# One layer of block attention and routed feed-forward: in each pair of groups the second layer's matmuls, or the attends, go in front of the chunk scores

## The chip, the cores and the metric

The kernel runs on one core of a Trainium2 chip. The metric is the time on the device in microseconds (us). The kernel before takes 1277.58 us (median of 3 runs, 1277.31 to 1277.77). The names used below: TensorE (PE, with PEld for its weight loads), VectorE (DVE), ScalarE (ACT), GpSimd (POOL), and SyncE (SP), which only issues transfers.

## What is computed

For each of 16 batches of 512 tokens with 128 features:

```python
xn = layernorm(x)
out = x + attention(xn) + ffn(xn)
# attention: 16 heads of 8; blocks of 64 tokens. Block 0 attends to all 8 blocks,
#   block n > 0 to blocks n-1, n, n+1; softmax, times V, times Wo, plus bias
# ffn: h = xn @ Wm + bm, cut into 8 heads of 16; each (token, head) gets a softmax over
#   16 experts, of which the best 2 are kept with their weights;
#   gelu(h @ W1[e] + b1[e]) @ W2[e] + b2[e], 64 hidden units per expert; times Wo
```

The kernel computes all 16 experts and multiplies each result by its gate, which is 0 for those that were not chosen. The matrices of 16 and 8 features are split into sums of bf16 parts and stacked, so that one bf16 matmul gives an fp32-like product.

## The kernel before, in words

The kernel is written engine by engine, each with its own program and with semaphores between them. Each engine runs its instructions strictly in the written order: nothing is rescheduled. A round of the outer loop is one batch: a softmax phase (`softmax_phase`) for batch b and then a gelu phase (`gelu_phase`) in which TensorE works on three batches at once. There are 16 gelu phases: the first has no attention of a batch before it to finish, the last has no next batch to prepare, and the 14 between have all the parts named here.

The gelu phase has 16 pairs of groups, pair i being groups 2i and 2i+1. The pieces of a pair on TensorE are:

- `hidden(gi)` (line 916): two bf16 matmuls of 512 columns, the first layer of 4 experts, into one half of the ring of PSUM banks. ScalarE reads that half with the gelu (line 564) and frees it.
- `score_chunks(i)` (line 896): 8 or 12 pairs of small bf16 matmuls on 64x64 tiles, raw scores of which only the row maxima are wanted. They fill two PSUM banks, `s_bank` and `c_bank`. VectorE takes the maxima of the one and then of the other (`take_max`, line 697).
- `second(i - 2)` (line 927): four fp32 matmuls of 512 columns, the second layer, into `u_bank` or `g_bank`. VectorE multiplies them by the gates (`gate_half`, line 719). It starts at pair 2.
- `attend(1, ...)` (line 965): in pairs 0, 1 and 2, probabilities times values for half of the heads of the batch before, into `g_bank`.
- behind both groups, a piece that uses `s_bank` or `c_bank` once more, in pairs 0 and 2 to 9, and 15. In `c_bank`: turning the attention result (pair 0, line 980; pair 4, line 989), the output projection (pair 5, lines 996 and 997) and the projections t, q, k of the next batch (pairs 7, 8, 9, line 852). In `s_bank`: the values (pair 2, line 881), the other turn (pair 3, line 980), the turned input of the next batch (pair 6, line 847), the turned maxima (pairs 8 and 15, lines 906 and 908), and the logits (line 862). Each is read out by VectorE or ScalarE before the bank is used again. In this text such a piece is called the extra piece of its pair.

`claim(free, use, name)` makes TensorE wait until the use of a bank ahead of `name` has been read out. `score_chunks` claims both banks, an extra piece claims its own, `second` claims `u_bank` or `g_bank` and waits for the gelu of its two groups.

VectorE's order in pair i is the maxima of `s_bank`, the maxima of `c_bank`, `gate_half(i - 2)`, and then the read-out of the extra piece.

Of the kernel before, what the change touches and what calls it, by code (L numbers as in the profile page):

```python
# [53 lines left out]
def key_range(i):  # L54

    if i == 0:
        return 0, N
    return BZ * (i - 1), BZ * min(i + 2, NBK)
# [30 lines left out]
def uses_of_gelu(with_out, early):  # L89

    s, c, u, g = [], [], [], []
    for i in range(PAIRS):
        s.append(("ch", 2 * i))
        c.append(("ch", 2 * i + 1))
        if with_out and i == 0:
            g.append("att1")
        if i >= LAG:
            (u, g)[(i - LAG) % 2].append(("sec", i - LAG))
        if with_out and i == TURN_O0:
            c.append("o0")  # L100
        if i == VALUES:
            s.append("values")
        if with_out and i == TURN_O1:
            s.append("o1")
        if with_out and i == TURN_BACK:
            c.append("back")
        if with_out and i == OUT:
            c.append("out")
        if early and i == TURN_XN:
            s.append("xn")  # L110
        if early and i == PROJ_T:
            c.append("t")
        if early and i == PROJ_Q:
            c.append("q")
        if early and i == PROJ_K:
            c.append("k")
        if i == MAX0:
            s.append("max0")
        if i == MAX1:
            s.append("max1")  # L120
        if early and i == LOGITS:
            s.append("logits")
    return s, c, u, g
# [58 lines left out]
def program(nc, x, first, weights, rows, biases, w1b1, minus_d, zeros_d, out):  # L182
    with ExitStack() as ctx:
# [648 lines left out]
        def _(pe):  # L832
# [6 lines left out]
            def claim(free, use, name):  # L839

                wait(pe, free, use.before(name))
# [12 lines left out]
            def project_t():  # L854
                pe.wait_ge(s_free, s_use.full("xn"))
                project(wm_sb, "t")
# [28 lines left out]
            def score_chunks(i, p):  # L885

                g = i // 2
                claim(s_free, s_use, ("ch", 2 * i))
                claim(c_free, c_use, ("ch", 2 * i + 1))
                for pieces in CHUNK_PIECES[i % 2]:  # L890
                    for crossed, (qb, k0, width, col) in enumerate(pieces):
                        lo = key_range(qb)[0] + k0
                        for ab in range(2):
                            rows = slice(HALF * ab, HALF * (ab + 1))
                            half = ab ^ crossed
                            ins = mm((s_bank, c_bank)[crossed][HALF * half:HALF * (half + 1), col:col + width],  # L896
                                     q_st[p][rows, g, qb * BZ:(qb + 1) * BZ], k_st[p][rows, g, lo:lo + width],
                                     start=True, stop=True)
                        if crossed == 0 and pieces is CHUNK_PIECES[i % 2][-1]:
                            ins.then_inc(s_full, 1)  # L900
                ins.then_inc(c_full, 1)
# [10 lines left out]
            def hidden(gi, p):  # L912
                h = HEAD_ORDER[gi // 4]
                for a in range(2):
                    t = 2 * (gi % 4) + a
                    ins = mm(ring[:, gi % 2, a, :], w1_st[:, t * P:(t + 1) * P], t_st[p][:, h, :], start=True, stop=True)  # L916
                ins.then_inc(ring_full, 1)

            def second(n):

                bank, full, free, use = ((u_bank, u_full, u_free, u_use), (g_bank, g_full, g_free, g_use))[n % 2]
                claim(free, use, ("sec", n))
                pe.wait_ge(hid_ready, hid_s.at(2 * n + 2))
                for a in range(4):
                    t = 4 * (n % 2) + a
                    slot = (2 * n + a // 2) % G_RING
                    ins = mm(bank[32 * a:32 * (a + 1), :], w2_sb[:, t, :], hid[:, slot, a % 2, :], start=True, stop=True)  # L927
                ins.then_inc(full, 1)
# [25 lines left out]
            def attend(grp, ms):  # L954

                bank, full, free, use = ((u_bank, u_full, u_free, u_use), (g_bank, g_full, g_free, g_use))[grp]
                if 0 in ms:
                    claim(free, use, f"att{grp}")
                for m in ms:
                    for lo, width in query_runs(m):  # L960
                        n = next(k for k in range(2) if m in [a for a, _ in UNITS[k]])
                        col = dict(UNITS[n])[m] + n * UNIT_WIDTH[0]
                        off = 0 if lo == 0 else BZ
                        for q in range(4):
                            ins = mm(bank[32 * q:32 * (q + 1), lo:lo + width], v_dg[:, V_ORDER.index(m), 4 * grp + q, :],  # L965
                                     prob_half[grp][:, q, col + off:col + off + width],
                                     start=(m == 0), stop=(m == NBK - 1), skip_group_check=True)
                if NBK - 1 in ms:
                    ins.then_inc(full, 1)

            def turn_o(grp):

                bank, full, free, use = ((c_bank, c_full, c_free, c_use), (s_bank, s_full, s_free, s_use))[grp]
                claim(free, use, f"o{grp}")
                if grp == 0:
                    pe.wait_ge(u_free, att0_free[0])
                else:
                    pe.wait_ge(g_free, g_use.full("att1"))
                for j in range(NT):
                    ins = nc.tensor.transpose(bank[:, j * P:(j + 1) * P], o_sb[:, grp, j * P:(j + 1) * P], ident[:, :])  # L980
                ins.then_inc(full, 1)
# [3 lines left out]
            def turn_back():  # L985
                pe.wait_ge(s_free, s_use.full("o1"))
                claim(c_free, c_use, "back")
                for j in range(NT):
                    ins = nc.tensor.transpose(c_bank[:, j * P:(j + 1) * P], o_tok[:, j, :], ident[:, :])
                ins.then_inc(c_full, 1)  # L990
# [38 lines left out]
            def gelu_phase(p, with_out, early):  # L1029
                for use, order in zip(banks, uses_of_gelu(with_out, early)):  # L1030
                    use.phase(order)
                pe.wait_ge(t_in, t_in_s.up(16 * NTERM))
                for i in range(PAIRS):
                    for gi in (2 * i, 2 * i + 1):
                        if gi >= 2:
                            pe.wait_ge(hid_ready, hid_s.at(gi - 1))
                        elif with_out:
                            pe.wait_ge(prob_ready, prob_s.at(gi - 1))
                        hidden(gi, p)
                        if gi == 0:  # L1040
                            pe.wait_ge(q_in, q_in_s.up(16 * (NTERM + 2)))
                            pe.wait_ge(k_in, k_in_s.up(16 * NTERM))
                        if gi % 2 == 0:
                            score_chunks(i, p)
                            if with_out and i in ATTEND_AT:
                                attend(1, ATTEND_AT[i])
                            if i >= LAG:
                                second(i - LAG)
                    if with_out and i == TURN_O0:
                        turn_o(0)  # L1050
                    if i == VALUES:
                        values()
                    if with_out and i == TURN_O1:
                        turn_o(1)
                    if with_out and i == TURN_BACK:
                        turn_back()
                    if with_out and i == OUT:
                        project_out()
                    if early and i == TURN_XN:
                        turn_xn()  # L1060
                    if early and i == PROJ_T:
                        project_t()
                    if early and i == PROJ_Q:
                        project(wq_sb, "q")
                    if early and i == PROJ_K:
                        project(wk_sb, "k")
                    if i == MAX0:
                        turn_max(0)
                    if i == MAX1:
                        turn_max(1)  # L1070
                    if early and i == LOGITS:
                        logits()
# [90 lines left out]
```

## Time and profile before

| | |
|---|---|
| median of 3 runs | 1277.58 us |
| the profiled execution | 1277.36 us |
| its span in the profile | 1275.3 us, so 2.1 us lie around it |
| PE busy | 1046.0 us, 82% |
| DVE busy | 899.6 us, 71% |
| ACT busy | 808.1 us, 63% |
| POOL busy | 431.4 us, 34% |
| chain that ended last, by engine | PE 63%, DVE 25%, ACT 6% |

A row of the timeline gives the start and the length in us, then engine, line, operation and operands. In brackets stands how long the engine had been idle before it and what ended that. Matmuls overlap, so the length of a group is a little more than the distance to the start of the next one. All the times in the text that are written T, or counted from T, start at the first matmul of a pair's chunk scores.

### The profile page before, as it was taken

The numbers are of one execution on the slowest core, as the hardware profiler recorded it, in microseconds if no ns is written. First come the engines' busy times: TensorE is split into PE (matmuls) and PEld (weight loads), VectorE is DVE, ScalarE is ACT, GpSimd is POOL, SyncE is SP. The second block draws the span as 40 slices with busy tenths as digits, with TensorE's granted clock in tenths as the row PEclk, the third lists the DMA queues.
The fourth block names the chain that finished last, engine by engine and source line by source line (L and its number), as shares of the span: only waits on it lengthen the run. The fifth ranks groups of instructions, "written<-read, shape, count | busy, mean of one in ns | idle before, by whom it ended". The sixth has DMA issues, their size and how long they took to land.

```text
span 1275.3 us, 34950 instructions
## 1 busy us (share of the span) xinstructions
PE 1046.0 (82%) x14880; PEld 467.2 (37%) x14880; DVE 899.6 (71%) x1760; ACT 808.1 (63%) x882; POOL 431.4 (34%) x411
## 2 busy tenths in 40 slices
PE   2597888878788797888878788887888888788896
PEld 1124334343333434334343343434334343343434
DVE  8777676676776766777676777767777676766771
ACT  1377575766757566584765767567584665757674
POOL 4361341615216061251614316051251614316120
PEclk9999999999899998999989999899998999999998
DMA  1863547435374543547434474544546435464430
GB/s 53 163 114 75 106 87 150 87 74 100 70 144 87 110 94 67 119 87 141 95 70 97 74 149 87 106 79 81 123 88 133 93 65 109 76 142 87 87 66 11
DMA packets 114147, 122.56 MB, mean 96 GB/s; under 512 B 19053, under 2 KB 80877, under 8 KB 113886
## 3 DMA queue, kind: packets, MB, share of 16 engines
q1 hardware_dynamic: 113994, 120.33, 48.4%
q8 instruction: 119, 1.95, 0.6%
q14 instruction: 34, 0.28, 0.1%
HBM read 10.24 MB, written 4.19 MB: 11 GB/s over the span
## 4 chain that ended last, share of the span: by engine, by line
PE 63%; DVE 25%; ACT 6%; issue 3%; SPq 1%; POOL 0%; DMA 0%; ACTq 0%; DVEq 0%
PE ring L916 15%; PE g_bank L927 10%; PE u_bank L927 9%; PE s_bank L896 7%; PE g_bank L965 4%; ACT arena L548 3%; PE c_bank L852 2%; PE ring L949 2%; DVE gates L661 2%; DVE v_dg L686 2%; ACT arena L564 2%; DVE top L660 2%; PE u_bank L965 2%; PE c_bank L996 1%; DVE gate_two L668 1%
## 5 line engine op out<-in xcount | busy, mean ns | idle before, releaser
L564 ACT ACTIVATE arena<-ring 128x1024 f32<-128x1024 f32 x512 | 509.0, 1022 | 313.7 <-PE ring L916 312.8
L464 POOL TENSOR_TENSOR gated<-gated 128x512 f32<-128x512 f32 x128 | 162.4, 1269 | 788.7 <-DVE gated L719 785.5
L916 PE MATMUL ring<-t_st,w_st 99*128 99x512 bf16 x1024 | 296.7, 388 | 0.0
L548 ACT ACTIVATE arena<-ring 128x1024 f32<-128x1024 f32 (+1 forms) x256 | 217.7, 925 | 107.0 <-PE ring L949 107.0
L697 DVE TENSOR_REDUCE mx<-s_bank 128x1 f32<-128x512 f32 (+1 forms) x256 | 160.0, 625 | 141.5 <-PE s_bank L896 140.8
L896 PE MATMUL s_bank<-k_st,q_st 64*64 64x192 bf16 (+1 forms) x1280 | 98.1, 247 | 86.1 <-DVE v_dg L686 17.5
L916 PEld LDWEIGHTS ring<-t_st,w_st 99*128 99x128 bf16 x1024 | 74.6, 98 | 251.1 <-ACT arena L564 190.8
L697 DVE TENSOR_REDUCE mx<-c_bank 128x2 f32<-128x384 f32 (+1 forms) x384 | 165.4, 458 | 0.0
L927 PE MATMUL u_bank<-arena,weights 128*32 128x512 f32 x1024 | 136.9, 607 | 0.0
L927 PE MATMUL g_bank<-arena,weights 128*32 128x512 f32 x1024 | 136.4, 605 | 0.0
L719 DVE SCALAR_TENSOR_TENSOR gated<-u_bank,first,gated 128x512 f32<-128x512 f32 x128 | 95.2, 744 | 49.7 <-PE u_bank L927 49.6
L949 PE MATMUL ring<-q_st,k_st 64*64 64x64 bf16 (+2 forms) x4096 | 100.1, 224 | 31.8 <-ACT arena L548 31.6
L896 PEld LDWEIGHTS s_bank<-k_st,q_st 64*64 64x64 bf16 x1280 | 48.3, 105 | 206.2 <-issue 129.5
L719 DVE SCALAR_TENSOR_TENSOR gated<-g_bank,first,gated 128x512 f32<-128x512 f32 x128 | 96.0, 750 | 20.7 <-PE g_bank L927 19.8
L949 PEld LDWEIGHTS ring<-q_st,k_st 64*64 64x64 bf16 x4096 | 71.0, 113 | 99.7 <-ACT arena L548 74.2
L896 PE MATMUL c_bank<-k_st,q_st 64*64 64x192 bf16 (+1 forms) x1280 | 98.0, 248 | 0.0
L872 PE MATMUL s_bank<-first,gate_two 128*128 128x128 f32 x64 | 17.8, 434 | 61.9 <-DVE gate_two L668 50.4
L965 PE MATMUL u_bank<-arena,v_dg 128*32 128x64 f32 (+3 forms) x1664 | 68.4, 307 | 0.0
L965 PE MATMUL g_bank<-arena,v_dg 128*32 128x64 f32 (+3 forms) x1664 | 58.4, 283 | 0.3 <-ACT arena L548 0.3
L896 PEld LDWEIGHTS c_bank<-k_st,q_st 64*64 64x64 bf16 x1280 | 46.1, 105 | 0.0
L965 PEld LDWEIGHTS u_bank<-arena,v_dg 128*32 128x32 f32 x1664 | 38.5, 121 | 13.5 <-issue 2.6
L965 PEld LDWEIGHTS g_bank<-arena,v_dg 128*32 128x32 f32 x1664 | 36.8, 109 | 10.7 <-ACT arena L548 0.6
(107 smaller groups left out, 1255.8 us busy)
## 6 DMA issues: line engine op xcount, KB each, us to landing
gated<-gates SPq DMA_DIRECT2D x256, 256.0 KB, 5.4
t_st<-t_parts SPq DMA_DIRECT2D x96, 128.0 KB, 4.8
q_st<-q_parts SPq DMA_DIRECT2D x96, 128.0 KB
k_st<-k_parts SPq DMA_DIRECT2D x96, 128.0 KB, 2.9
xt<-in_x SPq DMA_DIRECT2D x16, 256.0 KB, 3.6
y<-in_x SPq DMA_DIRECT2D x16, 256.0 KB, 3.2
out<-y SPq DMA_DIRECT2D x16, 256.0 KB, 3.1
q_st<-m_parts SPq DMA_DIRECT2D x192, 4.0 KB, 1.7
```

The lines of the kernel that those rows point to most:

```text
L464: nc.gpsimd.tensor_tensor(gated[:, 2 * j, :], gated[:, 2 * j, :], gated[:, 2 * j + 1, :], ALU.add).then_inc(halves_added, 1)
L548: nc.scalar.activation(prob_half[g // 4][:, g % 4, at:at + UNIT_WIDTH[n]], src, ACT.Exp).then_inc(prob_ready, 1)
L564: nc.scalar.activation(hid[:, gi % G_RING, :, :], ring[:, gi % 2, :, :], ACT.Gelu).then_inc(hid_ready, 1)
L660: link(nc.vector.tensor_reduce(per_head(2 + n, False), by_expert(c1), AX.X, ALU.max))
L661: link(nc.vector.tensor_tensor(by_expert(one), by_expert(c1), per_head(2 + n), ALU.is_equal))
L697: ins = nc.vector.tensor_reduce(mx[g // 4][k % 2][:, at:at + n], bank[:, col:col + n * width].rearrange("p (n w) -> p n w", n=n), AX.X, AL ...
L719: nc.vector.scalar_tensor_tensor(gated[:, n, :], bank[:, :], b2col[:, n % 2:n % 2 + 1], gated[:, n, :], ALU.add, ALU.mult).then_inc(free, 1)
L896: ins = mm((s_bank, c_bank)[crossed][HALF * half:HALF * (half + 1), col:col + width], q_st[p][rows, g, qb * BZ:(qb + 1) * BZ], k_st[p][row ...
L916: ins = mm(ring[:, gi % 2, a, :], w1_st[:, t * P:(t + 1) * P], t_st[p][:, h, :], start=True, stop=True)
L927: ins = mm(bank[32 * a:32 * (a + 1), :], w2_sb[:, t, :], hid[:, slot, a % 2, :], start=True, stop=True)
L949: ins = mm(ring[HALF * half:HALF * (half + 1), n, bank, c0:c0 + width], k_st[p][rows, g, m * BZ:(m + 1) * BZ], q_st[p][rows, g, lo:lo + wi ...
L965: ins = mm(bank[32 * q:32 * (q + 1), lo:lo + width], v_dg[:, V_ORDER.index(m), 4 * grp + q, :], prob_half[grp][:, q, col + off:col + off + ...
```

## The change

Three blocks of `gelu_phase` on TensorE change places. Behind `hidden(2i)`, `score_chunks(i)` stood ahead of `attend` and `second(i - 2)`; now it stands behind them. Nothing else is edited, on this or another engine, and no matmul is added or removed.

```diff
                         if gi % 2 == 0:
-                            score_chunks(i, p)
                             if with_out and i in ATTEND_AT:
                                 attend(1, ATTEND_AT[i])
                             if i >= LAG:
                                 second(i - LAG)
+                            score_chunks(i, p)
```

On TensorE, pair 4 of a full gelu phase, from the hidden group 8 to the scores of pair 5. Before:

```order
L916 MATMUL ring<-t_st,w_st 128x512 x2
L896 MATMUL s_bank<-k_st,q_st 64x192 x2
L896 MATMUL c_bank<-k_st,q_st 64x192 x2
L896 MATMUL s_bank<-k_st,q_st 64x192 x2
L896 MATMUL c_bank<-k_st,q_st 64x192 x2
L896 MATMUL s_bank<-k_st,q_st 64x128 x2
L896 MATMUL c_bank<-k_st,q_st 64x128 x2
L927 MATMUL u_bank<-arena,weights 32x512 x4
L916 MATMUL ring<-t_st,w_st 128x512 x2
L989 MATMUL c_bank<-first,o_tok 128x128 x4
L916 MATMUL ring<-t_st,w_st 128x512 x2
L896 MATMUL s_bank<-k_st,q_st 64x192 x2
```

And the same stretch now:

```order
L916 MATMUL ring<-t_st,w_st 128x512 x2
L927 MATMUL u_bank<-arena,weights 32x512 x4
L896 MATMUL s_bank<-k_st,q_st 64x192 x2
L896 MATMUL c_bank<-k_st,q_st 64x192 x2
L896 MATMUL s_bank<-k_st,q_st 64x192 x2
L896 MATMUL c_bank<-k_st,q_st 64x192 x2
L896 MATMUL s_bank<-k_st,q_st 64x128 x2
L896 MATMUL c_bank<-k_st,q_st 64x128 x2
L916 MATMUL ring<-t_st,w_st 128x512 x2
L989 MATMUL c_bank<-first,o_tok 128x128 x4
L916 MATMUL ring<-t_st,w_st 128x512 x2
L927 MATMUL g_bank<-arena,weights 32x512 x4
```

Between the scores and the extra piece in `c_bank` there stood the second layer and a hidden group, and now only the hidden group. Between the extra piece and the next scores there stood a hidden group, and now a hidden group and the second layer.

At the head of a full gelu phase the first attend moves in the same way, from behind the scores of pair 0 to ahead of them:

```order
-L896 MATMUL s_bank<-k_st,q_st 64x128 x2
-L896 MATMUL c_bank<-k_st,q_st 64x128 x2
 L965 MATMUL g_bank<-arena,v_dg 32x128 x4
 L965 MATMUL g_bank<-arena,v_dg 32x192 x4
 L965 MATMUL g_bank<-arena,v_dg 32x256 x4
+L896 MATMUL s_bank<-k_st,q_st 64x192 x2
+L896 MATMUL c_bank<-k_st,q_st 64x192 x2
```

## Rows read from the trace of the kernel before

**Rows 1.** Page, costliest groups: busy, mean ns | idle before, what ended it.
```profile
L896 PE MATMUL s_bank<-k_st,q_st 64*64 64x192 bf16 (+1 forms) x1280 | 98.1, 247 | 86.1 <-DVE v_dg L686 17.5
```
**Rows 2.** Timeline, TensorE and VectorE, pair 4 of one round: start, length.
```profile
211.87 0.27 PE L896 MATMUL s_bank<-k_st,q_st 64*64 64x192 bf16 x2 [0.48 <-DVE o_tok L734]
...
212.22 1.06 PE L927 MATMUL u_bank<-arena,weights 128*32 128x512 f32 x8
212.32 0.69 DVE L697 TENSOR_REDUCE mx<-s_bank 128x1 f32<-128x512 f32 x1 [0.51 <-PE s_bank L896]
212.93 0.74 DVE L697 TENSOR_REDUCE mx<-c_bank 128x2 f32<-128x384 f32 x2
...
213.22 0.60 PE L916 MATMUL ring<-t_st,w_st 99*128 99x512 bf16 x2
213.59 0.74 DVE L719 SCALAR_TENSOR_TENSOR gated<-u_bank,first,gated 128x512 f32<-128x512 f32 x1
213.79 0.42 PEld L989 LDWEIGHTS c_bank<-first,o_tok 128*128 128x128 f32 x4 [0.47 <-issue]
...
214.29 0.60 PE L916 MATMUL ring<-t_st,w_st 99*128 99x512 bf16 x2
214.49 0.69 DVE L740 COPY oT<-c_bank 128x512 f32<-128x512 f32 x1 [0.15 <-PE c_bank L989]
...
215.33 0.27 PE L896 MATMUL s_bank<-k_st,q_st 64*64 64x192 bf16 x2 [0.44 <-DVE oT L740]
```
**Rows 3.** Timeline of pair 11, which has no extra piece, same round.
```profile
238.16 0.27 PE L896 MATMUL s_bank<-k_st,q_st 64*64 64x192 bf16 x2
...
239.03 0.55 DVE L697 TENSOR_REDUCE mx<-c_bank 128x2 f32<-128x384 f32 x1
...
239.45 1.04 PE L916 MATMUL ring<-t_st,w_st 99*128 99x512 bf16 x4
...
240.42 0.27 PE L896 MATMUL s_bank<-k_st,q_st 64*64 64x192 bf16 x2
```
**Rows 4.** Timeline, first score matmul of pairs 1, 2, 3, 6 to 10.
```profile
200.50 0.27 PE L896 MATMUL s_bank<-k_st,q_st 64*64 64x192 bf16 x2 [0.57 <-DVE o_tok L734]
...
203.20 0.27 PE L896 MATMUL s_bank<-k_st,q_st 64*64 64x192 bf16 x2
...
208.63 0.27 PE L896 MATMUL s_bank<-k_st,q_st 64*64 64x192 bf16 x2 [1.09 <-DVE v_dg L686]
...
220.19 0.27 PE L896 MATMUL s_bank<-k_st,q_st 64*64 64x192 bf16 x2 [0.51 <-DVE y L746]
...
223.74 0.27 PE L896 MATMUL s_bank<-k_st,q_st 64*64 64x192 bf16 x2 [0.73 <-ACT xnT L522]
...
227.43 0.27 PE L896 MATMUL s_bank<-k_st,q_st 64*64 64x192 bf16 x2 [0.50 <-DVE t L628]
...
232.18 0.27 PE L896 MATMUL s_bank<-k_st,q_st 64*64 64x192 bf16 x2 [0.67 <-DVE m_parts L708]
...
235.85 0.27 PE L896 MATMUL s_bank<-k_st,q_st 64*64 64x192 bf16 x2 [0.49 <-ACT k L536]
```
**Rows 5.** Timeline, the three attends of the same round.
```profile
197.32 1.18 PE L965 MATMUL g_bank<-arena,v_dg 128*32 128x128 f32 x24
...
200.79 1.52 PE L965 MATMUL g_bank<-arena,v_dg 128*32 128x64 f32 x48
...
203.55 0.97 PE L965 MATMUL g_bank<-arena,v_dg 128*32 128x64 f32 x32
```
**Rows 6.** Timeline, VectorE's read-out of the values, pair 2.
```profile
207.05 1.53 DVE L686 TENSOR_TENSOR v_dg<-s_bank,rows 64x320 f32<-64x320 f32 x4 [0.17 <-PE s_bank L881]
```
**Rows 7.** Windows: two successive rounds, and pairs 0 to 9 of the first; stretch, length, busy times, granted clock.
```profile
173.69:251.03 77.34, 65.31 (x930) 29.11 (x931) 54.82 (x110) 50.48 (x56) 26.35 (x25) 0.96 0.50 97
251.03:327.34 76.31, 64.28 (x930) 28.84 (x931) 54.80 (x110) 50.41 (x56) 26.34 (x25) 0.98 0.51 99
196.98:235.85 38.87, 33.39 (x385) 14.57 (x385) 26.91 (x63) 22.05 (x25) 10.52 (x10) 1.00 0.57 119
```

## The prediction
> **What bounds the kernel now.** I read the page first: TensorE is the busiest engine and has most of the chain that ended last. Then the costliest groups, for TensorE's idle time: the one large entry inside the gelu phase is ahead of the chunk scores, 86.1 us in all [rows 1]. Then the timeline of one gelu phase, piece by piece. In a pair without an extra piece [rows 3] TensorE does not stop: scores to scores is 240.42 - 238.16 = 2.26 us, all of it matmuls (two hidden groups are 240.42 - 239.45 = 0.97 us). In a pair with an extra piece [rows 2] it stops ahead of the next scores, because they claim the bank that the extra piece filled. The nine stops of a round are 0.57, 1.09, 0.48, 0.44, 0.51, 0.73, 0.50, 0.67 and 0.49 us [rows 2, 4], 5.48 us together.
>
> The change puts matmuls into just these stops. So I looked at what they do where they stand now. Read rows 2 from T = 211.87. The second layer is issued from T+0.35 to T+1.35 (213.22), the hidden group until about T+1.8. Meanwhile VectorE takes the maxima of s_bank until T+1.14 and of c_bank until 212.93 + 0.74 = 213.67, T+1.80; the extra piece needs c_bank and begins its weight load at 213.79, T+1.92. So the second layer is now the cover for the maxima, and it just fits. The bank's own chain is closed: scores, maxima, extra piece, read-out, scores.
>
> **The change, part by part.** All pieces are the same; only their places differ. I follow one full round.
>
> *The c_bank pairs (0, 4, 5, 7, 8, 9).* Between scores and extra piece only the hidden group is left, so TensorE reaches the extra piece at about T+0.35+0.45 = T+0.8 and waits until the maxima of c_bank are out: T+1.80 for the 12-matmul pairs (even i) [rows 2], 239.03 + 0.55 - 238.16 = T+1.42 for the 8-matmul pairs (odd i) [rows 3]. That is a new stop of about 1.0 or 0.6 us. The extra piece starts hardly sooner than now. Behind it stand the hidden group and then the second layer, 1.00 us [rows 2]. The old stop covers of it its own length plus about 0.07 (a hidden group is drawn as 0.60 us but the next piece can begin after 0.53), so 0.93 us less the old stop is added: pair 4, 0.93 - 0.44 = +0.49, less 0.04 for the slightly earlier start, +0.45; pair 8, 0.93 - 0.67 = +0.26; pairs 7 and 9, 0.93 - 0.50 = +0.43 and +0.44, each less about 0.06 that the extra piece gains, +0.37 and +0.38. Pair 5 gains more at the extra piece: there VectorE is late with the maxima by 0.39 us, as it still normalises the next batch, and the longer pair 4 hides that; 0.93 - 0.51 - 0.39 = +0.03. In pair 0 the attend of pair 1 follows the extra piece, 1.52 - 0.07 = 1.45 us [rows 5], so 1.45 - 0.07 - 0.57 = +0.81. Sum +2.30 us.
>
> *The s_bank pairs (2, 3, 6).* s_bank is free 0.66 us before c_bank, T+1.14, so the extra piece starts at T+1.2 instead of behind the second layer at T+1.8: -0.59 in pair 6, then 0.93 - 0.73 = +0.20 for the second layer, -0.39. In pair 2 the read-out decides both times: VectorE has the maxima until T+1.80, the gate product 0.74 and a copy of about 0.6, then the values' 1.53 us [rows 6], which ends at T+4.6 and lets the scores go at T+4.65, against 208.63 - 203.20 = 5.43 now [rows 4]: -0.78. In pair 3 the gate product stands ahead of the read-out in the same way, and I take -0.18. Sum -1.35 us.
>
> *Pair 1 and the head and tail.* The first attend ahead of the first scores pushes them back by 1.18 - 0.07 = +1.11 us [rows 5]. Pair 1 contains the third attend, about 0.8 (0.97 drawn, with the next piece overlapping it), and a second layer, 1.00, in place of the second attend, 1.45: +0.35. At the tail the last second layer has left the way from the scores of pair 15 to the turned maxima; the maxima at T+1.42 and the gate product behind them take its place, and I estimate -0.29. Sum +1.17 us.
>
> *Pairs 10 to 14* have no extra piece; TensorE is full and the order within does not matter: 0. Scores to hidden group, and second layer to scores, are boundaries that the round does not show; I price them as scores to second layer, 0.35, and second layer to hidden group, 1.00 [rows 2].
>
> A full round: 2.30 - 1.35 + 1.17 = +2.12 us. Fourteen of them: +29.7. The first round has no attends or turns: roughly +0.1. The last has pairs 0 to 5 and the tail but not 6, 7 and 9: roughly +1.4. Sum +31 us, from 1277.36 for the profiled execution (1275.3 of span and 2.1 around it) to about 1308.5; that execution lies 0.2 under the median. Everything behind the gelu phase (VectorE's routing, the transfers of the turned maxima) starts later by the same amount as TensorE, so neither hides nor adds anything. POOL's split of k follows the gate product of pair 7, which is read in pair 9, and moves by 2 us too.
>
> **Bounds.** (a) The boundary from a hidden group to the second layer is not in the trace. I take 0.53, as to the scores; to the extra piece of rows 2 it is nearer 0.44. With 0.44, thirteen pairs gain 0.09 each, 16 us in all; I keep 0.53, since both followers are small tiles. The Trainium skill (TensorEngine Tiling (Array Packing), Key Properties) states that changing the tiling mode drains TensorE. By that rule this boundary costs a drain as hidden to scores does, which is the value taken; without it the sum would be the lower one. (b) Upwards, 0.05 us more at a boundary is 9 us in all. (c) Rounds come in two lengths, logits to logits 77.34 and 76.31 us, with a mean granted clock of 0.96 and 0.98 [rows 7]: the longer one spends more time at the lower clock level, 1.2 instead of 2.4 GHz. If half of the 14 rounds are of each kind now, all short would be -7 us and all long +7. I take neither.
>
> **Rivals.**
> *The stops simply fill (faster).* If the banks' maxima were out by the time TensorE arrives, each stop would go but for 0.1 us in pair 2: 5.4 us a round, 75 us in 14, 1202 us. For it speaks that the stops are real and on the chain. Against it: the maxima would have to be out at T+0.8 and not at T+1.42 or T+1.80. It decides for faster as soon as the new stops are shorter by 2.1 us a round, 0.23 us at each of nine.
> *The closed chain alone sets the pace (no change).* If the second layer fitted wholly beside the read-out in the c_bank pairs, their +2.30 would be 0, and a round would be -0.2: 1275 us. For it: in rows 2 the chain has no slack now. Against: from 214.29 the hidden group and the second layer need 1.53 us, until 215.8, and the bank is ready at 215.33.
> *The new stops cost the clock too (much slower).* Ten stops of 0.3 to 1.1 us would lie in a round, most of them longer than today's, and pair 2 keeps one of about 1 us. If the lower level came once more in each round, second layers and hidden groups would take twice as long for some 3 us: half of it is lost, about 1.6 us a round, 22 us more, 1331 us. Against: with the nine stops of today, one of them 1.09 us long [rows 4], the granted clock is 1.00 over pairs 0 to 9 [rows 7]. The Trainium skill (TensorE: Matmul & The Clock Gate, A second HAM failure mode: psum-queue depth-cycling) says that frequent short idles between groups of matmuls can make the clock oscillate; by it this rival would come true.
>
> **How the numbers follow.** The forecast, 1308 us: 0.80, its own range 1291 to 1323 from the bounds. Much slower: 0.07. No change: 0.07. Faster: 0.06. What this measurement can tell from no change is 0.2%, 2.6 us. Slower by more than that 0.88, within it 0.05, faster 0.07 (the no-change case is split, as it lies 2 us under). The range for 8 in 10 leaves out the two cases below and the upper half of the clock case: 1289 to 1324.
>
> **What would show it.** In the changed profile the idle time ahead of the chunk scores [rows 1] falls from 86 to about 20 us, nearly all of it behind the values. In its place TensorE and its weight loads wait for VectorE's maxima (line 697) ahead of lines 980, 989, 996, 852, 847 and 906: about 1.0 us in pairs 0, 4, 8 and 0.6 us in 5, 7, 9, some 90 us in all. Scores to scores becomes about 3.9 us in pair 4 (3.46 now), 3.2 in pair 6 (3.55), 4.05 in pair 9 (3.67), 4.65 in pair 2 (5.43), and still 2.26 in pair 11. If the new waits are there but total under 60 us, the time is nearer no change; if pairs 10 to 14 change their length, a boundary was mispriced; if the granted clock drops inside pairs 3 to 9, the clock rival is right.

## The result, and the profile after

The changed kernel takes 1305.33 us (median of 4 runs, 1304.65 to 1310.13) against 1277.44 us (4 runs, 1272.46 to 1277.77): the ratio is 1.0238, with a 95% interval of 1.0219 to 1.0257 (the ratio of the two medians alone is 1.0218). The forecast was 1308 us, slower, with a range of 1289 to 1324. Every ratio in this text leaves out runs that are more than 1.5% above the fastest of their kernel; only one kernel, named below, has such runs.

The profiled execution took 1305.93 us, with a span of 1303.8 us (1275.3 before). In the costliest groups of the page of the profile the stop has left the chunk scores: 8.0 us of idle time where [rows 1] had 86.1. Columns as there.

```profile
L916 PE MATMUL ring<-t_st,w_st 99*128 99x512 bf16 x1024 | 297.3, 389 | 0.0
...
L896 PE MATMUL s_bank<-k_st,q_st 64*64 64x192 bf16 (+1 forms) x1280 | 98.0, 248 | 8.0 <-DVE v_dg L686 5.5
...
L852 PE MATMUL c_bank<-xnT,weights 128*128 128x512 f32 x64 | 36.7, 656 | 24.4 <-DVE mx L697 23.2
```

The stops stand elsewhere. These are TensorE's waits in the changed kernel: what waited for what, total us, times, longest.

```profile
PE c_bank L852 <- DVE mx L697: 33.2, 45, 0.9
...
PE c_bank L989 <- DVE mx L697: 15.0, 15, 1.0
PE c_bank L980 <- DVE mx L697: 13.6, 15, 0.9
...
PE s_bank L906 <- DVE mx L697: 9.5, 17, 0.6
PE c_bank L996 <- DVE mx L697: 8.6, 15, 0.6
...
PE s_bank L847 <- DVE mx L697: 5.0, 15, 0.3
PE s_bank L881 <- DVE mx L697: 3.8, 16, 0.2
PE g_bank L927 <- DVE o_sb L725: 3.4, 15, 0.2
```

The seven rows that name VectorE's maxima (line 697) add up to 88.7 us. So 78 us of stops ahead of the chunk scores were removed and 89 us ahead of the extra pieces were made. That is 11 us net, and the span grew by 28.5. TensorE waits 5.3 us more ahead of the logits (line 862, 20.1 to 25.4 us) and 3.4 for g_bank, and its busy time grew by 9.5 us (1046.0 to 1055.5). Most of this last term is in the pairs, at full granted clock: from scores 0 to scores 10 of the round shown TensorE is busy for 34.10 us and not 33.39 [rows 7]. A hidden group that had the extra piece right behind it took 0.45 us (pair 6 before, 221.53 to 221.98); with a stop behind it, it is drawn at its full 0.60 or 0.61. Line 697 also enters the chain that ended last, with 10% of the span. The timeline of pair 4 shows one such exchange; it answers to [rows 2].

```profile
214.70 0.27 PE L896 MATMUL s_bank<-k_st,q_st 64*64 64x192 bf16 x2
...
215.05 0.61 PE L916 MATMUL ring<-t_st,w_st 99*128 99x512 bf16 x2
215.15 0.69 DVE L697 TENSOR_REDUCE mx<-s_bank 128x1 f32<-128x512 f32 x1 [0.55 <-PE s_bank L896]
...
215.76 0.74 DVE L697 TENSOR_REDUCE mx<-c_bank 128x2 f32<-128x384 f32 x2
...
216.65 0.63 PE L989 MATMUL c_bank<-first,o_tok 128*128 128x128 f32 x4 [1.00 <-DVE mx L697]
...
217.12 0.60 PE L916 MATMUL ring<-t_st,w_st 99*128 99x512 bf16 x2
...
217.65 1.06 PE L927 MATMUL g_bank<-arena,weights 128*32 128x512 f32 x8
...
218.64 0.27 PE L896 MATMUL s_bank<-k_st,q_st 64*64 64x192 bf16 x2
```

Counted from T = 214.70: the hidden group is issued from T+0.35 and the maxima of c_bank are out at T+1.80, exactly where they were before. TensorE stands for 1.00 us and starts line 989 at T+1.95. The next scores go without any stop, but at T+3.94 and not at T+3.46, since the second layer now lies on the way to them.

The times of all pairs, each the distance between the first score matmuls of two successive pairs, in one round of each kernel (us; the last column is from the scores of pair 15 to the logits):

```
pair            0    1    2    3    4    5    6    7    8    9    10-14   tail
before        3.52 2.70 5.43 3.24 3.46 4.86 3.55 3.69 4.75 3.67   11.44   3.74
after         4.33 3.02 4.55 3.02 3.94 4.89 3.27 4.02 5.01 4.02   11.44   3.64
forecast      4.33 3.05 4.65 3.06 3.91 4.89 3.16 4.06 5.01 4.05   11.44   3.45
```

The forecast row is worked out from the terms of the prediction, added to the row of before. From scores 0 to scores 15 a round grew by 1.21 us and the tail shrank by 0.10. What is left of the round, from the logits to scores 0, has the routing and the first attend in it. Over the 14 full rounds its mean went from 22.76 to 23.67 us, +0.91, where the attend adds 1.11 (line 965 at 198.67, the scores at 199.78); the difference of -0.2 is the clock, told further down. Together 1.21 - 0.10 + 0.91 = 2.02 us a round, 28.2 us in 14 rounds, of 28.5 us in the spans.

### The profile page after: what moved, and what is told of

Same layout as the page of the kernel before. It is cut to its first block, busy times and chain, and to the rows that moved or that the text cites. A ratio compares the mean times of both kernels' runs of the same rounds, so it can differ in the third digit from the quotient of the medians.

```text
span 1303.8 us, 34950 instructions
## 1 busy us (share of the span) xinstructions
PE 1055.5 (81%) x14880; PEld 454.0 (35%) x14880; DVE 888.7 (68%) x1760; ACT 814.8 (62%) x882; POOL 432.7 (33%) x411
## 3 DMA queue, kind: packets, MB, share of 16 engines
q8 instruction: 119, 1.95, 0.6%
## 4 chain that ended last, share of the span: by engine, by line
PE 57%; DVE 34%; issue 5%; ACT 3%; SPq 1%; POOL 0%; DMA 0%; ACTq 0%; DVEq 0%
PE ring L916 12%; DVE mx L697 10%; PE u_bank L927 9%; PE g_bank L927 7%; PE s_bank L896 6%; PE g_bank L965 4%; PE c_bank L852 4%; ACT arena L548 3%; PE ring L949 2%; DVE gates L661 2%; PE u_bank L965 2%; DVE gated L719 2%; DVE v_dg L686 2%; DVE top L660 2%; DVE xn L623 2%
## 5 line engine op out<-in xcount | busy, mean ns | idle before, releaser
L965 PE MATMUL u_bank<-arena,v_dg 128*32 128x64 f32 (+3 forms) x1664 | 73.1, 322 | 0.0
L872 PE MATMUL s_bank<-first,gate_two 128*128 128x128 f32 x64 | 12.0, 316 | 62.9 <-DVE gate_two L668 50.5
L852 PE MATMUL c_bank<-xnT,weights 128*128 128x512 f32 x64 | 36.7, 656 | 24.4 <-DVE mx L697 23.2
```

The costliest lines, as they stand in the source:

```text
L852: mm(c_bank[:, :], weight[:, :], xnT[:, :], start=True, stop=True).then_inc(c_full, 1)
```

## The experiments

All of them are compared with the kernel before on the same chip. Its median there was between 1276.65 and 1276.89 us each time, so the runs can be set beside each other too. The edits are short; `AHEAD` is the set of pairs in which the new order holds, so that before is the empty set and after is `range(16)`.

```diff
+                            if i not in AHEAD:
+                                score_chunks(i, p)
                             if with_out and i in ATTEND_AT:
                                 attend(1, ATTEND_AT[i])
                             if i >= LAG:
                                 second(i - LAG)
-                            score_chunks(i, p)
+                            if i in AHEAD:
+                                score_chunks(i, p)
```

### The change in two parts

First `AHEAD = (0, 1, 2)`.

> One part of the change alone: the attends and the second layer stand ahead of the scores only in pairs 0, 1 and 2; pairs 3 to 15 as in the kernel before. Theory: +1.0 at the head, +0.8 in pair 0, +0.3 in pair 1, and pair 2 gives back about 0.8, since its values start sooner: +1.3 us a round, 1277 + 15 x 1.3 = about 1296 us. Rival (the loss is in the six c_bank pairs after it): under +0.5 us a round, below 1285 us.

Measured: 1299.45 us (1295.29 to 1303.34), ratio 1.0182 (1.0157 to 1.0208). Pairs 0, 1 and 2 take 4.33, 3.02 and 4.55 us, as in the whole change, and the rest are as before: the rival falls. The median is some 3 us over the forecast; the profiled execution, the fastest of the four with 1295.29 us, is not. The mean granted clock of the four goes from 0.973 in that one to 0.956 in the slowest. In the profiled one the way from scores 0 to scores 15 is 1.2 to 1.6 us longer in 6 of the 14 full rounds than in the others, and in such a round the granted clock falls as a stop in front of pair 3 ends, and stays low for most of pair 3. The timeline of the stop, and the windows around it (stretch, length, busy times of PE, PEld, DVE, ACT and POOL, granted clock, DMA):

```profile
205.25 0.60 PE L917 MATMUL ring<-t_st,w_st 99*128 99x512 bf16 x2
207.52 0.37 PE L897 MATMUL s_bank<-k_st,q_st 64*64 64x192 bf16 x2 [1.67 <-DVE v_dg L687]
...
207.99 1.93 PE L928 MATMUL g_bank<-arena,weights 128*32 128x512 f32 x8
```

```profile
204.00:206.00 2.00, 1.69 (x34) 1.13 (x34) 2.00 (x6) 1.09 (x2) 0.00 (x0) 1.00 0.90 163
206.00:207.50 1.50, 0.00 (x0) 0.00 (x0) 1.45 (x5) 0.92 (x1) 0.00 (x0) 0.92 0.81 209
207.50:210.90 3.40, 3.38 (x20) 0.97 (x21) 1.77 (x3) 0.01 (x1) 0.08 (x1) 0.53 0.86 176
```

Here pair 2 is still in the new order and pair 3 in the old one, so the stop behind the values has nothing to fill it and is 1.67 us long. Behind it the second layer takes 1.93 us instead of 1.06, and pair 3 takes 4.68 us instead of 3.24. This is the prediction's clock rival, in a kernel that it was not made for. The same stop stands in the other 8 rounds too, and there the clock does not fall; what decides between them is not shown.

Then `AHEAD = range(3, 16)`.

> The other part alone: the second layer stands ahead of the scores in pairs 3 to 15; pairs 0 to 2 as in the kernel before. Theory: pair 2 costs nothing more, as its stop of 1.09 us takes the second layer, pair 3 gives 0.2 back, pairs 4 to 9 cost 0.45, 0.4, -0.3, 0.3, 0.3 and 0.35 and the tail gives 0.1: +0.9 to +1.3 us a round, about 1293 us. Rival (the stops of pairs 2 to 9 simply fill once the attends are left alone): -4 us a round, below 1225 us.

Measured: 1291.37 us (1290.74 to 1292.86), ratio 1.0121 (1.0106 to 1.0136). Pairs 3 to 9 take 3.02, 3.94, 4.88, 3.28, 4.02, 5.01 and 4.02 us. By their medians the two parts cost 22.6 and 14.6 us alone, 37 us, and 28 us together. By the spans of the profiled executions it is 17.9 and 14.1, 32.1 us, against 28.6. Pair by pair the parts do add up. What does not is the clock. The first part's mean from scores 0 to scores 15 is 51.19 us, and 50.56 in the rounds without the fall, 0.63 us a round; the second part loses 0.07 in pair 0, where some rounds still start at the lower level. Against this the stretch from the logits to scores 0 grew by 0.47 and 0.07 us in the parts and by 0.91 in the whole. That leaves 0.34 us a round, 4.7 us in 14. The rest is that the first part's median lies 4 us over its profiled execution, for which there is no trace.

### One stop alone

`AHEAD = (3,)`: one second layer goes into the longest stop of before.

> The second layer stands ahead of the scores in pair 3 alone, so that it goes into the longest stop of all, the 1.09 us behind the values of pair 2. Theory (what is gained at one end of a bank's chain is lost at the other): the stop takes the second layer at no cost, but in pair 3 the read-out of the turned result on VectorE, behind maxima and gate product, then sets the pace: -0.2 us a round, 3 us in all, 1274 us. Rival (a filled stop is gained): -1.0 us a round, 1262 us.

Measured: 1273.53 us (1272.77 to 1274.02), ratio 0.9972 (0.9960 to 0.9983). Pair 2 keeps 5.43 us with the second layer in its stop, and pair 3 goes from 3.24 to 2.98. A microsecond of matmuls has gone into the stop, and 0.26 us of it shows, since the stop at the end of pair 3, for VectorE's read-out (line 735 here), goes from 0.48 to 0.88 us.

### Is it the maxima?

VectorE reduces only the first 16 columns of each block; these two kernels leave the other columns out of the maxima.

```diff
-bank[:, col:col + n * width].rearrange("p (n w) -> p n w", n=n),
+bank[:, col:col + n * width].rearrange("p (n w) -> p n w", n=n)[:, :, 0:16],
```

> The kernel before, but VectorE reduces only the first 16 columns of each block of scores, so that the maxima of a pair take about 0.5 us instead of 1.35 (most columns are left out of the maxima; the scores themselves are all computed). Theory: little changes, since the second layer covers the maxima: about -0.5 us a round, near 1270 us. Rival (VectorE's load is what bounds the phase): far faster, below 1240 us.

Measured: 1268.7 us (2 runs), ratio 0.9934 (0.9916 to 0.9952).

> The changed kernel with the same short maxima (most columns are left out of them). Both banks are then free at about T+1.0 when TensorE arrives at T+0.8. Theory: now the stops do fill and the change is worth what the first rival of the prediction said: about -4.5 us a round against the kernel before, near 1215 us, and 50 us or more under the kernel before with short maxima. Rival (the loss does not come from waiting for the maxima): the change still costs about 25 us, near 1295 us.

Measured: 1189.64 us (2 runs), ratio 0.9315 (0.9298 to 0.9332). That is 25 us under the expected 1215: from scores 0 to scores 15 a round takes 44.94 us and not 50.31, and the tail 2.90 and not 3.74, where 4.5 us a round were expected in all; the stretch from the logits to scores 0 takes 0.45 us more. In the old order short maxima are worth 8 us, in the new one 116 us. And the change itself, which costs 28 us with the full maxima, gains 79 us with the short ones: the same matmuls in the same two orders. That is the gain of the prediction's first rival, 75 us, under the condition which it named. The change is therefore not bad by its matmuls or by the borders between them; it takes away the cover of a wait. Short maxima also bring VectorE's read-outs forward, so these two runs alone do not tell the wait for the maxima from VectorE's load; the next pair of runs, in which VectorE does the same work in another order, does. With short maxima in the new order, the longest waits of TensorE's matmuls are the three at the routing, in the softmax phase and at the logits, and its waits for the maxima come to 0.2 us in all:

```profile
PE s_bank L873 <- DVE gate_two L669: 50.4, 15, 3.4
PE ring L950 <- ACT arena L549: 31.5, 82, 0.9
PE s_bank L863 <- DVE m_parts L709: 21.7, 15, 1.5
```

### The bank that is waited for first

The whole maxima, but in the c_bank pairs VectorE takes those of c_bank ahead of those of s_bank.

```diff
+C_FIRST = (0, 4, 5, 7, 8, 9)
...
-                    take_max(2 * i)
-                    take_max(2 * i + 1)
+                    for k in ((1, 0) if i in C_FIRST else (0, 1)):
+                        take_max(2 * i + k)
```

> The changed kernel, with one more edit: in the pairs whose extra piece uses c_bank (0, 4, 5, 7, 8, 9) VectorE takes the maxima of c_bank ahead of those of s_bank. Theory (the new stops are the wait for c_bank's maxima): c_bank is free about 0.66 us sooner in even pairs and 0.47 us in odd ones, so the extra piece starts that much sooner; 3 x 0.66 + 3 x 0.47 = 3.4 us a round off, 78.6 becomes 75.2, and the whole about 1258 us, under the kernel before. Rival (the loss comes from the second layer's new neighbours, or from fewer pairs of small and large tiles overlapping, not from the maxima): the order of two reductions of equal total length changes nothing, about 1305 us.

Measured: 1276.59 us (1274.55 to 1278.78), ratio 1.0002 (0.9993 to 1.0012). The rival falls, since the swap is worth 29 us; but the expectation was 1258 us, and missed by 19. Two sizes were wrong. One is the gain of a pair: 0.55, 0.56, 0.21, 0.42, 0.41 and 0.42 us in pairs 0, 4, 5, 7, 8 and 9, 2.57 a round and not 3.4. In pair 5 VectorE still normalises the next batch, as it did before the change, and in pair 8 the turned maxima need s_bank, which is now the later one. The timeline of pair 4, VectorE's two reductions and what waited:

```profile
210.25 0.27 PE L898 MATMUL s_bank<-k_st,q_st 64*64 64x192 bf16 x2
...
210.74 0.76 DVE L699 TENSOR_REDUCE mx<-c_bank 128x2 f32<-128x384 f32 x2 [0.59 <-PE c_bank L898]
211.41 0.68 DVE L699 TENSOR_REDUCE mx<-s_bank 128x1 f32<-128x512 f32 x1
...
211.64 0.63 PE L991 MATMUL c_bank<-first,o_tok 128*128 128x128 f32 x4 [0.44 <-DVE mx L699]
```

The stop of 1.00 us is 0.44 here. The maxima of c_bank are out at T+1.25 and not at T+1.80: 0.55 us sooner and not 0.66, as they take 0.76 us and begin at T+0.49, where those of s_bank took 0.69 from T+0.45. The other wrong size is the clock: the stretch from the logits to scores 0 has a mean of 24.19 us in this run and 23.67 in the changed kernel. Per round that is 2.57 - 0.52 = 2.05 us, 28.7 us in 14, of 31.4 between the two spans; nearly all the rest is in the first and the last phase.

> The kernel before, with the same edit on VectorE alone. Theory: there the second layer covers the maxima in either order and TensorE reaches the extra piece no sooner than T+1.8; only pair 5, where the maxima are late by 0.39 us, and pair 4 (0.04) gain: about -0.4 us a round, 1271 to 1278 us. Rival (taking c_bank first is a gain by itself, whatever stands between): as much as in the changed kernel, -3.4 us a round, 1228 us.

Measured: 1268.45 us (1267.96 to 1270.05), ratio 0.9942 (0.9927 to 0.9957). Pairs 4 and 5 move, 3.46 to 3.26 and 4.86 to 4.63, 0.43 us a round, as forecast in all, though pair 4 has more of it. The rest stay but for 0.02 us. The second layer covers the maxima in either order, as the theory says. The time is 2.5 us under the expected range; in the profile the stretch from the logits to scores 0 is 0.16 us a round shorter than before, 2.3 us in 14, in which VectorE's order is the same.

> Both edits together where they should help: the second layer ahead of the scores in pairs 3 to 15, and VectorE takes the maxima of c_bank first in pairs 0, 4, 5, 7, 8 and 9. Theory: against the kernel before, pairs 3 to 9 change by -0.2, -0.2, -0.45, -0.3, -0.1, -0.45 and -0.1 and the tail by -0.1: -1.9 us a round, about 1249 us, the fastest of all. Rival (another wait, for the read-out on VectorE behind its maxima of s_bank and the gate product, takes the place of the one removed): no gain against the kernel before, 1270 us or more.

Measured: 1255.18 us (1254.85 to 1256.99), ratio 0.9833 (0.9818 to 0.9848). Against before, pairs 3 to 9 change by -0.22, -0.07, -0.18, -0.28, -0.09, -0.16 and -0.07 us. It lacks 6 us of the forecast: pairs 4, 5 and 8 fall short of theirs by 0.13, 0.27 and 0.29 us, 10 us in 14 rounds, and the stretch from the logits to scores 0 gives some 4 of them back, with 22.45 us against 22.76 before.

### Other matmuls as the cover

If matmuls ahead of the extra piece are free and those behind it are paid, the hidden group behind it should go ahead of it, too. It does so in pairs 3 to 9. `group(g)` is `hidden(g)` with its wait for a free half of the ring; the extra pieces come behind these lines, and the old loop over the two groups of a pair is left out:

```diff
+EARLY = range(3, 10)
...
                 for i in range(PAIRS):
...
+                    if i - 1 not in EARLY:
+                        group(2 * i)
...
+                    group(2 * i + 1)
+                    if i in EARLY:
+                        group(2 * i + 2)
```

> The changed kernel, with one more move on TensorE: in pairs 3 to 9 the next hidden group goes from behind the extra piece to ahead of it, so that two hidden groups stand between scores and extra piece. VectorE is as in the kernel before. Theory (matmuls behind the extra piece are paid in full, matmuls ahead of it fill the wait for the maxima): 0.53 us off in each of the c_bank pairs 4, 5, 7, 8, 9, somewhat less in pair 6, nothing in pair 3, where VectorE sets the pace; about -2.9 us a round, near 1262 us. Rival (the length of a pair is the sum of its matmuls and its stops, and a stop only moves): no change, 1305 us.

Measured: six of the nine runs lie between 1271.3 and 1285.85 us, with a median of 1279.16 and a ratio of 1.0027 (0.9999 to 1.0055); the other three took 1293.28, 1297.21 and 1300.91, and the median of all nine is 1285.21. The pairs do what was expected in kind: 3.02 to 2.98, 3.94 to 3.50, 4.89 to 4.81, 3.27 to 2.84, 4.02 to 3.60, 5.01 to 4.76 and 4.02 to 3.59 us, 2.1 us a round against the changed kernel, where 2.9 were expected. Pairs 5 and 8 are the ones that gain much less than 0.53. Of the 2.1 us, 0.9 is lost to the clock at the head of the rounds in the profiled execution, and the runs of this kernel lie 30 us apart. So the expected 1262 us was missed by 17 us at the median of the six, and against the kernel before the move makes no difference that can be told.

> The same move, in the kernel that has the second layer ahead of the scores in pairs 3 to 15 and takes c_bank's maxima first. Theory: TensorE now reaches the extra piece at T+1.25 to T+1.33, when c_bank is free, so nearly no stop is left on either side: pairs 3 to 9 take 3.0, 3.25, 4.25, 2.8, 3.2, 4.2 and 3.2 us, -2.3 us a round, about 1221 us. Rival (VectorE's maxima, gate product and read-out in a row now set the pace): -1 us a round or less, 1240 us or more.

Measured: 1228.85 us (1226.25 to 1231.11), ratio 0.9629 (0.9611 to 0.9647). Pairs 3 to 9 take 2.98, 3.25, 4.39, 2.84, 3.18, 3.91 and 3.81 us. That is 8 us over the expected 1221: pair 9 was expected at 3.2 us and waits 0.43 us for VectorE's maxima ahead of its extra piece. The stop ahead of line 989 (here 992) is gone, and 0.23 us is left behind the extra piece, by VectorE's own queue. Timeline of pair 4:

```profile
203.97 0.27 PE L899 MATMUL s_bank<-k_st,q_st 64*64 64x192 bf16 x2 [0.21 <-DVE o_tok L737]
...
204.31 1.04 PE L919 MATMUL ring<-t_st,w_st 99*128 99x512 bf16 x4
205.36 0.63 PE L992 MATMUL c_bank<-first,o_tok 128*128 128x128 f32 x4
205.92 1.07 PE L930 MATMUL g_bank<-arena,weights 128*32 128x512 f32 x8
207.22 0.27 PE L899 MATMUL s_bank<-k_st,q_st 64*64 64x192 bf16 x2 [0.23 <-DVE oT L743]
```

Two edits to VectorE's order follow. `gate_half(i - 2)` goes behind the read-out of the extra piece, in `READ_FIRST = (3, 4, 5, 7, 8)` and then in pair 3 alone (`READ_FIRST = (3,)`). At the dots stand the read-outs of pairs 0 to 5, and then the statistics and the normalisation of the next batch (pairs 1 and 4) and the read-outs of pairs 7 and 8.

```diff
-                    if i >= LAG:
+                    if i >= LAG and i not in READ_FIRST:
                         gate_half(i - LAG)
...
+                    if i in READ_FIRST and i < PROJ_T:
+                        gate_half(i - LAG)
...
+                    if i in READ_FIRST and i >= PROJ_T:
+                        gate_half(i - LAG)
```

> The same again, and in pairs 3, 4, 5, 7 and 8 VectorE reads the extra piece out before it does the gate product. Theory: pairs 3, 4 and 8 lose the gate product from their chain, 0.2 to 0.4 us each, and its 0.75 us then delays the next maxima in part: -0.7 us a round against the run without it, about 1211 us. Rival (VectorE is full there, so the order of its work does not matter): the same as without it.

Measured: 1237.84 us (1235.85 to 1240.55), ratio 0.9704 (0.9682 to 0.9725): 9 us slower than without it. Pairs 3 and 4 do gain 0.3 us each (2.69, 2.95). But pairs 5, 8 and 9 take 5.00, 4.23 and 4.49 us instead of 4.39, 3.91 and 3.81, as the gate product of pair 4 now stands ahead of the normalisation, which stands ahead of pair 5's maxima, and that of pair 8 directly ahead of pair 9's maxima: TensorE waits 0.68 us for them in pair 5 (0.07 without the edit) and 1.11 in pair 9 (0.43). Both the theory (-0.7 a round) and the rival (no change) missed the sign. The order matters: the read-out first gains the pair that it is done in up to 0.3 us, and can cost the next pair more.

> The fastest kernel so far (second layer ahead in 3 to 15, c_bank's maxima first, two hidden groups ahead of the extra piece in pairs 3 to 9), with the read-out ahead of the gate product on VectorE in pair 3 alone. Theory: pair 3 goes from 2.98 to 2.69 us as it did when all five pairs were changed, and pair 4 keeps 3.25, since the gate product of pair 3 then runs while TensorE has no use for VectorE: -0.3 us a round, 4 us, about 1225 us. Rival (the gate product delays the maxima of pair 4 by what pair 3 gains): 1229 us, no change. The clock behind the routing can hide either by some us.

Measured: 1227.0 us (1217.76 to 1230.99), ratio 0.9601 (0.9552 to 0.9650). Pair 3 takes 2.70 us and the others stay, so the mechanism is as expected. The medians differ by 2 us and the runs overlap, so the two kernels can't be told apart by their times. They are the two fastest with the whole maxima.

## Why the prediction was right, and where its steps missed

**What bounds the pair.** Right. Bank, maxima, extra piece and read-out form a closed chain, and its parts kept their places: the maxima of c_bank are out at T+1.80 (even pairs, 12 score matmuls) and T+1.42 (odd pairs, 8) in both kernels.

**The c_bank pairs.** +2.30 us a round forecast, 0.81 + 0.48 + 0.03 + 0.33 + 0.26 + 0.35 = +2.26 measured. The new stops were forecast at about 1.0 and 0.6 us and are 0.90 to 1.00 and 0.58 to 0.67; TensorE's waits for the maxima were forecast at some 90 us in all and are 88.7.

**The s_bank pairs.** -1.35 forecast, -0.88 - 0.22 - 0.28 = -1.38 measured. The sum hides two misses of 0.1 us, one each way. In pair 6 the extra piece starts at T+1.29 rather than T+1.2. In pair 2 the time to the next scores, 4.55 us, is 0.1 shorter than the 4.65 to which the chain on VectorE had been summed. That the sum is right to 0.03 us is luck.

**The stop of pair 2.** Missed: the prediction kept a stop of about 1 us behind the values and 20 us in all ahead of the scores; the stop is 0.37 us and the total 8.0. The step that failed is TensorE's own way through the pair. Behind the values the next hidden group was taken as followed at once by the second layer; in fact this layer claims g_bank, which the copy at line 725 frees late, so that TensorE stops 0.23 us for a bank that the prediction did not look at. In the timeline of pair 2 the scores start at 207.13:

```profile
208.33 1.15 PE L881 MATMUL s_bank<-weights,xnT 128*64 128x64 f32 x32 [0.24 <-DVE mx L697]
...
209.41 0.60 PE L916 MATMUL ring<-t_st,w_st 99*128 99x512 bf16 x2
...
210.24 1.07 PE L927 MATMUL g_bank<-arena,weights 128*32 128x512 f32 x8 [0.23 <-DVE o_sb L725]
...
211.68 0.27 PE L896 MATMUL s_bank<-k_st,q_st 64*64 64x192 bf16 x2 [0.37 <-DVE v_dg L686]
```

A part of the miss is arithmetic: with the values at T+1.2, 1.08 us for them, 0.53 and 1.00 us, TensorE arrives at T+3.8, which leaves 0.84 us to T+4.65 and not 1. The pair ends with VectorE all the same, so it costs nothing.

**Head, pair 1, tail.** Pair 1: +0.35 forecast, +0.32. Tail: -0.29 forecast, -0.10. This term was mis-sized, by 2.7 us in 14 rounds, the largest miss of a single term; it was called an estimate, and no row stood for it.

**The border from a hidden group to the second layer** was priced at 0.53 us, the upper of two values. It is 217.65 - 217.12 = 0.53 in pair 4, and pairs 10 to 14 kept their 11.44 us to the hundredth. Taken at 0.44 it would have made the sum 16 us too low. The Trainium skill's sentence that changing the tiling mode drains TensorE (TensorEngine Tiling (Array Packing), Key Properties) pointed the same way; the trace agrees in so far as this border costs what the one to the scores costs, and more than the 0.45 us to a full-size extra piece.

**The clock.** Bound (c) was put at 7 us either way and taken as 0. What it came to: the clock's share is 0.91 - 1.11 = -0.2 us a round, -3 us in 14. Twelve of the 14 rounds fell into the shorter kind; before, half of them did. Kind against kind the stretch from the logits to scores 0 went from 22.24 to 23.44 and from 23.28 to 24.36 us, +1.20 and +1.08, about the attend. That the total fits so well is in part luck: the tail, 2.7 us too low in the forecast, and the clock, 3 us left out of it, nearly cancel. The sum of the steps is 1308.5 us and the profiled execution took 1305.93. Of these 2.6 us, 1.5 are in the 14 full rounds (2.12 forecast, 2.02 measured) and 1.1 outside them, where 0.4 came of the 1.5 that had been allowed.

**The rivals.** That the stops simply fill is refuted for this kernel, and shown to hold once the maxima are short. That the closed chain alone sets the pace is refuted by the c_bank pairs: five of the six grew by 0.26 to 0.81 us, pair 5 by the 0.03 that was forecast. That the new stops cost the clock did not happen between scores 0 and 15 of any of the 14 full rounds of the changed kernel, where the granted clock stays at 1.00, but it did in one of its two parts alone. (The first phase of the changed kernel begins at the lower level, which lasts until 55.1 us; the clock went down at 31.2 us, ahead of its scores 0 at 47.8, so the new stops are not the cause.)

## What to carry to other kernels

Before moving work into a stop, look at what it covers where it stands: in a closed chain over one buffer, the work that is to be moved may be hiding a wait at another link. Ask which wait ends last at both ends of the move, and compare the work moved (1.00 us) with the two slacks, not with the stop alone. And when a wait for a buffer decides, the consumer's own order is a lever: to empty first the buffer that is wanted first turned this change from a loss of 28 us into a draw. With the old order kept in pairs 0 to 2 it gave 22 us, and with a second hidden group as cover on top 48 us.

## What the runs showed of the hardware that was not expected

The time of a round depends on how it falls against the granted clock. From the logits to scores 0 TensorE has a pause of 3.4 us ahead of the turned gates, and the clock goes down to its lower level, 1.2 instead of 2.4 GHz, for some time around it. The kernel before alternates strictly between two kinds of round. The changed kernel has the short kind 12 times and once a third kind. The windows of two of its rounds, logits to logits:

```profile
176.34:254.93 78.59, 65.22 (x930) 27.95 (x931) 54.14 (x110) 50.88 (x55) 26.36 (x25) 0.98 0.52 97
726.53:807.38 80.85, 67.90 (x931) 29.41 (x931) 54.22 (x110) 50.87 (x55) 26.37 (x25) 0.94 0.48 95
```

In the changed kernel with the next hidden group ahead of the extra piece, four kinds of the stretch from the logits to scores 0 stand in one execution. Three of them are shown (the fourth takes 24.34 us); the program is the same in each:

```profile
252.24:277.71 25.47, 20.61 (x434) 11.78 (x434) 15.40 (x22) 16.76 (x20) 3.38 (x5) 0.80 0.18 34
801.85:825.02 23.17, 18.22 (x435) 10.44 (x436) 15.31 (x22) 15.55 (x19) 3.38 (x5) 0.93 0.12 27
1031.69:1053.77 22.08, 16.72 (x434) 9.59 (x434) 15.31 (x22) 15.55 (x19) 3.39 (x5) 1.00 0.15 33
```

Between the first and the last lie 3.4 us in each of 14 rounds, up to 47 us in the whole, and which kind a round is stays the same for up to nine rounds on end. That is a likely reason for the 30 us between the runs of this kernel. Only one of them has a trace, but the mean granted clock of each is known and goes the same way: 0.973 in the run of 1271.3 us, 0.947 in that of 1285.21 and 0.929 in that of 1300.91. A change that shifts a round by a few tenths of a us can so gain or lose several us that belong to none of its steps. The Trainium skill (TensorE: Matmul & The Clock Gate, A second HAM failure mode: psum-queue depth-cycling) says that short idles between groups of matmuls can make the clock oscillate. The run with the new order in pairs 0 to 2 alone agrees for a stop of 1.67 us, in 6 of 14 rounds; the changed kernel, with ten stops of up to 1.00 us between the scores of pairs 0 and 15, does not.
